# Graph kernel: count blocks trail the scatters by five turns in place of six

**Trace summary.** How to read it: one execution, slowest core, us unless ns; L and a number is a source line. 1 busy time by engine, 2 the same in 40 slices (tenths; PEclk the granted TensorE clock), 3 DMA queues, 4 the chain that set the end, 5 groups by cost and what they waited for, 6 DMA issues and landing times. The chain is left out here.

```text
span 1762.2 us, 64042 instructions
## 1 busy us (share of the span) xinstructions
PE 1371.5 (78%) x21084; PEld 1149.0 (65%) x21084; DVE 1500.9 (85%) x6494; ACT 1130.0 (64%) x2289; POOL 1143.1 (65%) x1191
## 2 busy tenths in 40 slices
PE   4877777787877777787788787789948888888880
PEld 4654666666666656566666666688847878878770
DVE  9787999999999999999999999922268888888895
ACT  0232878878788778778887787774026666666660
POOL 7177777777777777777777777760016666666660
PEclk9999988888898898989888888899969999999995
DMA  6599556666566665555555555494748888888851
GB/s 249 176 319 302 156 172 188 178 199 196 175 186 189 195 187 184 171 171 175 163 170 162 176 170 158 158 363 182 263 142 242 245 242 244 243 244 241 245 165 14
DMA packets 277873, 352.55 MB, mean 200 GB/s; under 512 B 46280, under 2 KB 243034, under 8 KB 277716
## 3 DMA queue, kind: packets, MB, share of 16 engines
q1 hardware_dynamic: 243396, 294.40, 54.8%
q10 hardware_dynamic: 7200, 33.95, 5.2%
q0 software_dynamic: 27120, 22.03, 4.3%
HBM read 208.86 MB, written 141.34 MB: 199 GB/s over the span
## 5 line engine op out<-in xcount | busy, mean ns | idle before, releaser
L687 POOL DMA_INDIRECT records<-rec_r,pos_r x810 | 814.7, 1006 | 287.6 <-issue 230.5
L769 ACT ACTIVATE edges_or_nodes<-banks 128x1024 fp8e4<-128x1024 bf16 x325 | 315.1, 1023 | 13.6 <-PE banks L961 13.3
L1056 PE MATMUL banks<-edges_or_nodes,arena 125*128 125x81 bf16 x3900 | 261.3, 201 | 72.3 <-DVE banks L1527 46.1
L953 PE MATMUL banks<-keys_or_work 128*128 128x128 bf16 x1300 | 181.1, 297 | 163.4 <-DVE keys_or_work L1351 157.7
L953 PEld LDWEIGHTS banks<-keys_or_work 128*128 128x128 bf16 x1300 | 135.1, 120 | 259.0 <-DVE keys_or_work L1351 251.7
L1273 DVE SCALAR_TENSOR_TENSOR same<-brow_r,room_r,earlier 128x128 bf16<-128x128 f16 x810 | 274.6, 339 | 0.0
L1056 PEld LDWEIGHTS banks<-edges_or_nodes,arena 125*128 125x128 fp8e4 x3900 | 204.5, 96 | 101.5 <-DVE banks L1527 74.5
L1351 DVE TENSOR_TENSOR keys_or_work<-iota_g,kcur 128x1024 bf16<-128x1024 bf16 x325 | 213.1, 697 | 56.8 <-DVE pos_r L1326 25.1
L1059 PE MATMUL banks<-arena 125*128 125x32 bf16 x3900 | 252.0, 178 | 0.0
L793 ACT ACTIVATE rec_r<-banks,rec_r 128x48 f32<-128x48 f32 x810 | 172.4, 305 | 118.6 <-PE banks L934 118.3
L702 POOL TENSOR_TENSOR room_or_got<-room_or_got 128x256 f32<-128x256 f32 (+1 forms) x163 | 118.5, 727 | 193.4 <-ACT room_or_got L828 193.4
(11 more groups left out here) (211 smaller groups left out, 2740.2 us busy)
## 6 DMA issues: line engine op xcount, KB each, us to landing
arena<-ones_dram SPq DMA_DIRECT2D x325, 192.0 KB, 2.9
ones_dram<-edges_or_nodes SPq DMA_DIRECT2D x162, 384.0 KB
records<-blank ACTq DMA_DIRECT2D x50, 663.0 KB, 9.8
arena<-records SPq DMA_DIRECT2D x325, 102.0 KB, 3.1
brow_r<-bucket_dram SPq DMA_DIRECT2D x162, 160.0 KB
edges_or_nodes<-records SPq DMA_DIRECT2D x54, 465.0 KB
arena<-adj_dram SPq DMA_DIRECT2D x28, 832.0 KB, 7.6
adj_dram<-keys_or_work SPq DMA_DIRECT2D x162, 128.0 KB
```

Of the source, the lines that this page charges most:

```text
L687: pool.indirect_dma_start(reach, bass.IndirectOffsetOnAxis(ap=pos_r[:, r, c:c + 1], axis=0), rec_r[:, r, c, :], None).then_inc(stored[r], 16)
L769: nc.scalar.activation(wide_s[:, k, p, GROUP * LANES:], turned_ps(p), ACT.Copy, saturate=False).then_inc(S["turn_copied"], 1)
L953: last = nc.tensor.matmul(counts_ps[:, PAIR_G * p + t // 2, :], hot[:, 2 * k + p, 1, :, t // 2 + t % 2 * 2], hot[:, 2 * k + p, 0, :, t // ...
L1056: nc.tensor.matmul(got_ps(m)[:, i, t, 0:TW], hot_t[0:L, u, 1, t, :], t3[:, p, j * TW:(j + 1) * TW], start=(p == 0), stop=(p == 2), skip_gr ...
```

**Old kernel.**

| what | value |
|---|---|
| measured time, median of 3 | 1767.55 us (1766.49 to 1768.19) |
| the profiled execution's own time | 1763.91 us |
| its span | 1762.2 us |
| VectorE (DVE) busy | 1500.9 us, 85% |
| TensorE matmul (PE) busy | 1371.5 us, 78% |
| GpSimd (POOL) busy | 1143.1 us, 65% |
| ScalarE (ACT) busy | 1130.0 us, 64% |
| first and last scatter start | 77.2 and 1138.8 us |

**Computes.**

```python
def _L0_gnn_ref(row, col, x):
    deg = jax.ops.segment_sum(jnp.ones(r.shape), r, num_segments=n)
    dinv = jnp.where(deg > 0, jax.lax.rsqrt(deg), 0.0)
    w = dinv[r] * dinv[c]
    for _ in range(2):
        x = jax.ops.segment_sum(w[:, None] * x[c], r, num_segments=n)
    return x
...
gate = silu(edge_attr @ W1.T + b1) @ W2.T + b2 + adapt_logit
msg = gate * h[dst] * (cw * mj)[:, None]
agg = segment_sum(msg, src) / clip(segment_sum(mj, src), 1e-08)[:, None]
```

**Change tried.**

`LAG` goes from 6 to 5; `HEAD` stays 8 and `LATE`, the distance in chunks that tells late edges, stays 47.5. The rows of a turn's block are asked for at its second batch (in the tail at its first), once the scatters of the turns up to two back are in; before, it was at the first batch and up to three back. The other edits keep counts consistent: the wait for stored blocks before a fill has the same value as before, and the wait for keys is rewritten for an odd lag.

```diff
-LAG = 6
+LAG = 5
 TURN_G = 6
-LATE = BATCH * RING * (LAG - 2) - 12.5
+LATE = BATCH * RING * (LAG - 1) - 12.5
 LATE_STEP = 32.5
-HEAD = LAG + 2
+HEAD = 8
+assert HEAD >= LAG + 2
...
                 for r in range(2 * RING):
-                    done = times - 1 + odd if r < RING else times - 1
+                    done = times if r < RING else times - 1 + odd
                     hold(stored[r], 16 * BATCH * (min(done, TURNS // 2) if isinstance(done, int) else done))
...
             def feed(it, k, odd, times):
-                if k == 0 and not (isinstance(it, int) and it < LAG):
+                if k == (0 if isinstance(it, int) and it >= TURNS else 1) and not (isinstance(it, int) and it < LAG):
                     load_keys(it, odd, times)
...
-                        hold(adj_stored[r], 16 * (it - LAG - 3))
+                        hold(adj_stored[r], 16 * (it - PRE_FIRST + 1))
...
-                dve.wait_ge(kspan_in[odd], 16 * (times - LAG // 2 + 1))
+                dve.wait_ge(kspan_in[odd], 16 * (times - (LAG + 1 - odd) // 2 + 1))
```

**Effect.** Change in run time: +0.50%.

The kernel after takes 1779.01 us (median of 6 runs, 1771.32 to 1780.72) against 1767.87 us for the kernel before on the same chip (6 runs): slower, with a ratio of 1.0050, 95% interval 1.0030 to 1.0071, which is 8.8 us, between 5 and 13 (the medians lie 11.1 us apart; what follows goes by the ratio). The profiled execution took 1778.59 us, its span is 1776.9 us; so the two traces lie 14.7 us apart, more than the ratio says, and single marks in them have to be read with that in mind.

What follows compares the result with a forecast made beforehand. The prediction took VectorE to set the loop's pace, with GpSimd's scatters just behind. Adding 11 us at the start and taking 5 us off the tail gave 6 us slower, 1773.5 us, 8 times in 10 between 1762 and 1782.

Steps and rivals of the forecast that it cites:

- The start: At turn 5, VectorE waits for rows needing turn 3's scatters; positions complete 8 to 13 us late, 11 us taken.
- A delay of VectorE is passed on to the loop's end one to one: In the 54-turn loop, VectorE sets the pace with scatters just behind, so its delay reaches the end nearly in full.
- the rival: Queued scatters cover the start's stall, VectorE catches up, only the tail's 5 to 7 us remain: about 1762 us; faster, 0.22.
- No loss in the steady loop: In mid-loop, scatters start 1 us after positions and issue in 6.4 us of a 20 us turn: no loss expected.
- The tail, 5 us off: After the loop, three fewer batches save 5 us, less than a 13.5 us turn; block 150's wait and column sums remain.
- Six us in sum: Whole kernel: 11 us lost at the start less 5 us saved in the tail, 6 us slower, 1773.5 us.

**Why the prediction was right about slower, and where its sum was wrong.**

Main cause: at a lag of five the rows that a count block reads are younger by a turn, so their loads wait for scatters in SyncE's queue, once at the start of the loop and once behind the last scatter. The larger part is in the tail. The kernel after is 8.8 us slower (ratio 1.0050, 1.0030 to 1.0071). With the wait of turn 55, whose load is the first to need the last scatter, alone taken away (its rows read from an array that is always ready) it takes 1764.94 us, the time of the kernel before (1.0001, 0.9991 to 1.0011). With only the loop's waits taken away it is still 1.0028 (1.0016 to 1.0039). With both away it is faster than before, 0.9980 (0.9967 to 0.9993). As a sum in microseconds: -3.5 for the change without these waits, +8.5 for the tail's wait (1.0028 less 0.9980 of 1762), +3.7 for the loop's (1.0001 less 0.9980), together 8.7 against 8.8 measured. Each term is good to 2 to 3 us either way, and they come from three comparisons, so that they agree to a tenth is luck. I take the -3.5 for the three batches moved out of the tail; the kernel before has a wait for the last scatter too, which no run took away, but TensorE was idle for only 1.5 us of the 20 behind it.

| rows wait for scatters in | ratio to the kernel before | us |
|---|---|---|
| loop and tail (the change) | 1.0050 | +8.8 |
| tail only | 1.0028 | +4.9 |
| loop only | 1.0001 | +0.2 |
| neither | 0.9980 | -3.5 |

Turn 54, between the two, keeps its wait in all four.

- *The start: turn 5 stalls for rows, its positions come 8 to 13 us late, 11 taken.* Right in mechanism and, for the trace, in size: positions of turn 5 came at 186.94 in place of 177.40, after 6.98 us of waiting for rows asked for at 160.89. As a term of the time it was too large: the loop's waits cost 3.7 us by the runs. How late the loop ended differed between executions with that wait, 11 us in the kernel after and 7.5 us with only the tail's wait gone (keys of turn 54 at 1139.40 and 1136.00, before 1128.48). At turn 5 itself the second of these was 3.9 us late, not 9.5. The 3.7 us are an average over many executions; each trace shows one.
- *A delay of VectorE is passed on to the loop's end one to one.* Borne out, though the reason given was misread. The prediction had a batch's scatters start 1.03 us after its positions, but that row was a scatter of the batch before; VectorE's lead in the kernel before was over 9 us in turns 6 to 9. So the rival, that queued scatters cover the stall, was right for the moment: GpSimd did not stand idle in turn 5. But VectorE is the slower of the two, the lead is used up by the end (1.0 us from turn 45 on), and in all eight traces the last scatter starts 10.5 to 10.9 us after VectorE's last positions. A load held back in turn 5 of the kernel before, with nothing else changed, made positions 4.2 us late there and the last scatter 5.2 us late, 49 turns on, and the time 3.4 us longer (1.1 to 5.5). The pace of the loop did not react: 46 turns took 913.2 us after and 911.8 us before (up to 921.1 us in the other traces).
- *Why it can't be avoided by sparing turn 5.* This I had not seen. VectorE leads GpSimd by more than the new wait allows, so the first turn whose rows wait for scatters two turns back takes that lead away. With turns 5 to 7 freed, the lead was 13 us in turn 7; turn 8 stalled 5.46 us, the lead was 5.4 us, and keys were 5.2 us late by turn 10. With all turns of the loop freed the lead stayed at 13 us through turn 9, and the keys of turn 54 came at 1128.44, before 1128.48.
- *No loss in the steady loop.* Right: rows in the middle of the loop are there without a wait, even with a lead of 1.0 us.
- *The tail, 5 us off.* This step failed, in sign. The prediction named the wait of block 150 (the first that needs the last scatter) and the three column sums left over, and gave the wait no price as idle time, nor what stands behind it in SyncE's queue. Before, three batches and their column sums kept TensorE at work while the last scatters landed and the rows were fetched: 18.55 us of work in the 20 us from the start of the last scatter. After the change it is 11.54 us of work, one gap of 7.82 us, and a tail (last scatter to the end of the column sums) of 89.8 us in place of 84.9. The gap is not yet a wait for block 150's rows: batch 149 had its one-hots 10 us before it began, but ScalarE stood for 10.69 us without a buffer, because the store that frees it stood behind the waiting load. In the three traces in which the load of turn 55 waits, ScalarE's longest stand behind the last scatter is 10.1 to 11.0 us and TensorE's longest gap 7.2 to 7.8; in the three in which it doesn't wait, they are at most 3.6 and 1.4 us, and TensorE's work in the 20 us is 17.8 to 18.0 us again. How the cost divides between held stores and late rows was not tested, since those runs free both; a run with the stores ahead of the load would. With turn 55's wait gone the tail takes 80.3 us, 4.6 us under the kernel before; that is the saving the prediction had counted, and it is there only without the wait.
- *Six us in sum.* The total came out close, 8.8 us measured, by luck, out of two errors of opposite sign: the start over-priced by 7 us, the tail under-priced by 10.

The row load of turn 55 went out at 1154.50, 4.4 us after the last scatter's issue began (1150.13, 1.31 us on GpSimd). By the Trainium skill, "DMA: Bandwidth & Descriptors", section "Anatomy of one DMA — SWDGE (gpsimd) path", a DMA issued from GpSimd has a fixed cost of about 2 us, most of it until the last byte is confirmed in memory. The trace has a microsecond more: 3.1 us lie between the end of that instruction (1151.44) and the load, with SyncE's own steps in them, and no row parts the two.

**What to carry to other kernels.**

A lag between a producer and a reader pays for two things, the latency in the loop and the work that fills the drain after the last product; count what each engine has to do in the drain before taking a turn off. Where loads and stores share a queue in program order, a load that waits also holds the stores behind it, and with them the buffers that other engines need; price those too. A wait tightened by a turn is not priced by its slack in the steady state but by the lead that an engine has built up at the start: it is taken away once, in whichever turn waits first, and an engine that sets the pace did not get it back here in 45 turns. When a change moves work out of a tail, look at what that work was covering.

**What the runs showed of the hardware that was not expected.**

TensorE's granted clock fell with the gap. Before, it was 1.00 (2.4 GHz) in the 20 us from the last scatter's start. After, it was 1.00 from 1152 to 1154, just ahead of the 7.82 us of idling, 0.50 (1.2 GHz) from 1162 to 1166, behind it, and 1.00 again from 1168 on. With the rows of the whole loop from elsewhere and the tail's wait kept, the sixteen transposes of a batch after a gap of 7.21 us took 1.89 us, and 1.07 us one batch later:

```profile
1151.87 1.89 PE L966 MATMUL banks<-ident,keys_or_work 128*128 128x128 bf16 x16 [0.64 <-ACT edges_or_nodes L774]
...
1157.64 1.07 PE L966 MATMUL banks<-ident,keys_or_work 128*128 128x128 bf16 x16
```

So the first work after such a gap also ran slower. The low clock is not new as such: in the kernel before it was 0.50 from 1127 to 1136 too, a stretch in which TensorE had gaps of up to 3.56 us. In the kernel after the transposes behind the gap took 0.8 us longer than those of the next batch, and the first column sum behind it 1.2 us longer than the one ahead of the gap. So about 2 us of the tail's 8.5 may be the clock, an estimate from these rows; it was not measured apart.
